# A graph layer on one core: rows of the transposed copy, what is gathered with them, and how w is sorted

## The chip, the cores and the metric

One NeuronCore of a Trainium2 chip runs the whole program. The metric is the device time of one execution in microseconds, lower is better. A core has TensorE (matrix products into PSUM), VectorE, ScalarE and GpSimd (elementwise work) and SyncE, which here only issues transfers. SBUF is the memory on the chip, HBM the one beside it; 16 DMA engines move data between them.

## The reference

```python
h = maximum(layernorm(x), 0)                 # x: 2048 x 128
XW = h @ W                                   # W: 128 x 128
s_col = XW @ a[0, :128];  s_row = XW @ a[0, 128:]
Z = leaky_relu(s_row[:, None] + s_col[None, :], 0.01)
den = exp(Z)                                 # 2048 x 2048
num = adj @ den                              # adj: 2048 x 2048, f32, about 1% filled
att = where(num != 0, den / num, 0)
out = x + adj @ (att @ XW)
```

## The kernel before

`den` is not built as a matrix of exponentials of 2048 x 2048 sums. With the leaky slope, `den[i, j]` is either `exp(s_row[i] + s_col[j])` or its 0.01 power, by the sign of the sum. The kernel sorts the columns j by `s_col` (rank 0 to 2047) and cuts the sorted order into T = 16 blocks of 128. For a block J, each node i is either wholly on one side, or its own border falls into the block. What lies wholly on one side is summed up front in two rows per block, the "carries"; only the nodes whose border falls into the block need their own row. These nodes are packed into "slot steps" of R = 126 node rows and 2 carry rows. There are S = 32 steps, enough for the worst case; each block has at least one, and the steps left over at the end are empty. `w` is `exp(0.99 s_col + shift)`; a slot's coefficient for a column is `relu(gp * w + np)`, with two numbers gp and np for each slot.

Stages, in order:

1. x is loaded and normalised; adj is loaded in 16 tiles of 128 rows into `ring` (SyncE, L245), and TensorE turns each tile (`turn_adj`, L361, four groups of four transposes), ScalarE copying the result to `big` (`copy_turned`, L605). `big` holds the transpose in two halves h (columns of 1024).
2. VectorE computes each node's rank (L815, L818), then the places of nodes in slots: `member_ext`, `carry_w` (weights of the carries), `place`, `node_step`, `in_step`, `pick_lo`, `pick_hi`, `pick_row` (L895). TensorE's pick (L491) gives `slot_idx` (L914), the row number of each slot in HBM. Rank one-hots `lo_hot` (ScalarE, L655 and L658) and `sort_in` (GpSimd, L312) give w and the node numbers in sorted order in one product in f32 (L485). ScalarE copies w to `w_sorted` (L672); TensorE spreads it over the partitions in four quarters (L502) and ScalarE copies these to `w_bc` (L675).
3. SyncE stores the transposed copy to HBM, as `adj_t[h]`, in 8 pieces a half (`store_piece`, L247). A row of `adj_t` has HX = 1026 elements, 4104 bytes: 1024 of adj's column and the node's gp and np. Row 0 is a row of zeros, rows 1 to 2048 are the nodes, then 32 carry rows. Half 0 goes out as soon as tiles 0 to 7 are in place and SyncE has issued the loads; half 1 follows once tile 15 is copied, piece k after slot step 2k - 1. Behind half 0's pieces `xw` is stored in rows of 512 bytes (L257). ScalarE stores the carries (`store_carries`, L662) in four transfers.
4. GpSimd gathers, step by step (`gather`, L320; issue on L331), the 128 rows of a slot step by `slot_idx` into one of 8 half slots of `ring`; an empty slot has index 0 and fetches the row of zeros. Gathers 6 and 7 need the ring place of tile 15 free. All gathers wait for half 0's store, the carries' store and `slot_idx`. Sixteen gathers of xw rows (L316) are interleaved, one behind every second gather from step 8.
5. For each of the 64 slot steps g (32 for each half) ScalarE builds the coefficients `den_now` (`den`, L677 to L687) from `w_bc` and the two numbers at the end of the gathered row; TensorE multiplies (`slots`, L508, L520), and VectorE adds the result into `big` (`add`, L928). The order is written out by hand: DEN_LEAD = 3 coefficients ahead, tile 15 turned after step 2 (`H1_TURN`), the second half's carries in steps 5 to 12 (`H1_CARRIES`, L471), from step 16 on an inverse (ScalarE, L700 to L704), a scale (VectorE, L937) and an att (L945) per block, from step 21 the products with xw (`product`, L531), every second step in half 0. TensorE runs its queue in this order.
6. The products are turned, multiplied by adj (reloaded in its transposed form from `adj_t`, L267) in L551, turned, added to x and stored.

ScalarE's coefficient waits for its gather, since gp and np come with the row:

```python
act.wait_ge(gathered[k], 16 * (g // HALF_RING + 1))
J = nc.scalar.value_load(block_int[0:1, s:s + 1], min_val=0, max_val=T - 1)
nc.scalar.activation(den_now[:, k, :], w_bc[:, bass.ds(J * P, P)], ACT.Relu,
                     bias=half_slots[k][:, H + 1:HX], scale=half_slots[k][:, H:H + 1])
```

Of the kernel before, what the change touches and what calls it, by code (L numbers as in the profile page):

```python
# [21 lines left out]
P = 128  # L22
# [3 lines left out]
CH = 512  # L26
# [8 lines left out]
def build_gnn(nc, x, adj, w, a, out):  # L35
# [26 lines left out]
    DEN_LEAD = 3  # L62
# [6 lines left out]
    HX = H + 2  # L69
    ROWS = 1 + N + 2 * T  # L70
    FIRST_CARRY = 1 + N

    H1_TURN = {2: T - 1}
# [19 lines left out]
    with ExitStack() as ctx:  # L93
# [5 lines left out]

        adj_t = [nc.dram_tensor(f"adj_t{h}", (ROWS, HX), F32, kind="Internal").ap() for h in range(2)]  # L100
        adj_t_rows = [v[1:1 + N, :].rearrange("(t p) i -> p t i", p=P) for v in adj_t]
# [3 lines left out]

        big = sb("big", [P, T, 2 * HX])
        ring = sb("ring", [P, RING, 2 * HX])
# [6 lines left out]
        half_slots = [ring[:, k // 2, k % 2 * HX:(k % 2 + 1) * HX] for k in range(HALF_RING)]  # L114

        def half_of(h, t, first=0, n=H):
            return big[:, t, h * HX + first:h * HX + first + n]

        x_sb = reg_w[:, :].rearrange("p (t f) -> p t f", f=P)
        lo_hot = reg_w[:, :].rearrange("p (t r) -> p t r", r=P)  # L120
        pick_row = reg_sq[:, 0:T * P // 2].bitcast(BF16).rearrange("p (t r) -> p t r", r=P)
        pick_lo, pick_hi = [reg_sq[:, T * P // 2 + k * T * S // 2:T * P // 2 + (k + 1) * T * S // 2].bitcast(BF16).rearrange(
            "p (t s) -> p t s", s=S) for k in range(2)]
# [9 lines left out]
        def temp(*shape):  # L133
# [14 lines left out]
        w_aug = sb("w_aug", [P, FA])  # L148
# [3 lines left out]
        node = sb("node", [P, T])  # L152
        prow = sb("prow", [P, 1])
        prow_one = sb("prow_one", [P, 1])
        row_flag = sb("row_flag", [P, 4])
        carry_consts = sb("carry_consts", [2 * T, 2])
# [4 lines left out]
        gp_nat = sb("gp_nat", [P, T])  # L161
        w_nat = sb("w_nat", [P, T])
        w_sorted = sb("w_sorted", [P, T])
# [23 lines left out]
        in_step = den_now[:, 2:4, :].rearrange("p a b -> p (a b)").bitcast(BF16).rearrange("p (a b) -> p a b", b=S)  # L187

        before_short, ones_wide = [den_now[:, 0, k * P // 2:(k + 1) * P // 2].bitcast(BF16) for k in range(2)]
        no_row = den_now[0:6, 2:4, :].rearrange("p a b -> p (a b)")[:, 0:HX // 6]  # L190
# [3 lines left out]
        sort_in = reg_sq[:, 3 * N // 4:N].rearrange("p (t n) -> p t n", n=2 * T)  # L194
# [12 lines left out]
        names = """ld_x ld_w ld_a ident_zero consts tri_ok zeros_ok w_turned w_turned_sb wa_done wa_sb std_ok var_ok  # L207
            norm_ok h_turned h_sb xw_done xw_sb col_done row_done col_sb row_sb adj_turned adj_sb dve_step compared_ok
            later_counted max_ok top_spread shift_ok nat_ok exps_ok row_exp_ok values_ok w_clamped xw_stored xw_ok rank_ok lo_ok lo_square_ok
            lo_hot_ok sort_in_ok sorted_done sorted_ok node_sorted_ok w_inv_ok goes_on_ok bound_in_ok bound_done in_block_done place_done  # L210
            shorts_ok consts_ok consts_stored member_ok hit_ok weights_ok carry_done carry_sb_ok pick_ok pick_done slots_ok w_bc_done w_bc_ok den_ok num_done num_added
# [3 lines left out]
        (ld_x, ld_w, ld_a, ident_zero, consts, tri_ok, zeros_ok, w_turned, w_turned_sb, wa_done, wa_sb, std_ok, var_ok,  # L215
         norm_ok, h_turned, h_sb, xw_done, xw_sb, col_done, row_done, col_sb, row_sb, adj_turned, adj_sb, dve_step,
         compared_ok, later_counted, max_ok, top_spread, shift_ok, nat_ok, exps_ok, row_exp_ok, values_ok, w_clamped,
         xw_stored, xw_ok, rank_ok, lo_ok, lo_square_ok, lo_hot_ok, sort_in_ok, sorted_done, sorted_ok, node_sorted_ok, w_inv_ok, goes_on_ok, bound_in_ok,
# [17 lines left out]
        def _(sp):  # L236
# [10 lines left out]
            def store_piece(h, k):  # L247
                t = k * PIECE_T
                sp.dma_start(adj_t_rows[h][:, t:t + PIECE_T, :],  # L249
                             big[:, t:t + PIECE_T, h * HX:(h + 1) * HX]).then_inc(adj_t_stored[h], 16)  # L250
# [97 lines left out]
        def _(pe):  # L348
# [147 lines left out]
            for c in range(C):  # L496
                if c == 1:
                    pe.wait_ge(carry_sb_ok, 1)
# [508 lines left out]
```

## Time and profile before

| | |
|---|---|
| time, median of 3 runs | 390.33 us (389.86 to 391.07) |
| the profiled execution: its own time / its span | 389.18 / 387.4 us |
| TensorE busy | 322.6 us, 83% |
| VectorE / ScalarE / GpSimd busy | 218.9 / 190.2 / 89.2 us |
| moved by DMA | 89.85 MB, mean 232 GB/s |

The span is the profiled part of one execution; its own time is 1.8 us longer. PE is TensorE's matrix unit and PEld its weight loads, DVE is VectorE, ACT ScalarE, POOL GpSimd, SP SyncE; a name with q (SPq, ACTq, POOLq) is the engine's queue of instructions that issue transfers. A product in f32 takes two passes, so that each is recorded twice. "idle before <-" names what ended an engine's waiting.

### The profile page before, as it was taken

The numbers are of one execution on the slowest core, as the hardware profiler recorded it, in microseconds if no ns is written. First come the engines' busy times: TensorE is split into PE (matmuls) and PEld (weight loads), VectorE is DVE, ScalarE is ACT, GpSimd is POOL, SyncE is SP. The second block draws the span as 40 slices with busy tenths as digits, with TensorE's granted clock in tenths as the row PEclk, the third lists the DMA queues.
The fourth block names the chain that finished last, engine by engine and source line by source line (L and its number), as shares of the span: only waits on it lengthen the run. The fifth ranks groups of instructions, "written<-read, shape, count | busy, mean of one in ns | idle before, by whom it ended". The sixth has DMA issues, their size and how long they took to land.

```text
span 387.4 us, 4565 instructions
## 1 busy us (share of the span) xinstructions
PE 322.6 (83%) x1435; PEld 164.8 (43%) x1435; DVE 218.9 (57%) x328; ACT 190.2 (49%) x291; POOL 89.2 (23%) x100
## 2 busy tenths in 40 slices
PE   7999879940494885549999999999989969998995
PEld 2797866840241322113444444443434334443442
DVE  3979689400051333436899999999999970001011
ACT  1628978110240112129998878849999960001100
POOL 2000001001536433433577443434100000000000
PEclk9999998885598999996999999999999989999998
DMA  7957999999749999993789988887584711113012
GB/s 265 415 196 269 376 386 259 239 214 227 280 172 307 293 315 322 346 335 138 253 291 329 304 298 298 296 281 266 180 311 134 245 55 54 56 54 108 0 51 57
DMA packets 26899, 89.85 MB, mean 232 GB/s; under 512 B 2670, under 2 KB 7164, under 8 KB 24828
## 3 DMA queue, kind: packets, MB, share of 16 engines
q1 hardware_dynamic: 16644, 54.63, 44.6%
q0 software_dynamic: 9728, 34.67, 27.1%
q10 hardware_dynamic: 504, 0.27, 0.3%
q8 instruction: 11, 0.18, 0.2%
q14 instruction: 12, 0.10, 0.1%
HBM read 70.39 MB, written 19.18 MB: 231 GB/s over the span
## 4 chain that ended last, share of the span: by engine, by line
PE 57%; DMA 25%; DVE 6%; ACT 4%; issue 3%; SPq 2%; ACTq 1%; POOL 0%; DVEq 0%; POOLq 0%
PE ps L520 22%; PE ps L551 15%; PE ps L531 13%; DMA ring<-adj_t,slot_idx 13%; DMA adj_t<-big 9%; PE ps L358 3%; SPq L249 2%; ACT big L610 2%; DMA adj_t<-reg_sq 2%; DMA reg_w<-in_x 2%; DVE big L928 1%; DVE reg_w L779 1%; PE ps L403 1%; PE ps L412 1%; PE ps L420 1%
## 5 line engine op out<-in xcount | busy, mean ns | idle before, releaser
L520 PE MATMUL ps<-ring,den_now 128*128 128x512 f32 x256 | 127.4, 629 | 46.1 <-ACT den_now L686 43.2
L928 DVE SCALAR_TENSOR_TENSOR big<-big,goes_on,ps 128x1024 f32 x64 | 81.8, 1278 | 77.8 <-PE ps L520 77.5
L520 PEld LDWEIGHTS ps<-ring,den_now 128*128 128x128 f32 x256 | 47.2, 198 | 118.1 <-issue 83.7
L331 POOL DMA_INDIRECT ring<-adj_t,slot_idx x64 | 65.0, 1015 | 128.3 <-PE ps L520 79.1
L686 ACT ACTIVATE den_now<-reg_w,ring 128x128 f32 x64 | 30.8, 485 | 73.7 <-DMA ring<-adj_t,slot_idx 50.6
L551 PE MATMUL ps<-big,row_bc 128*128 128x512 f32 x128 | 58.0, 608 | 5.0 <-issue 3.7
L531 PE MATMUL ps<-big,table 128*128 128x512 f32 x128 | 60.0, 592 | 0.0
L945 DVE TENSOR_TENSOR big<-reg_n,reg_sq 128x1024 f32<-128x1024 f32 x32 | 39.1, 1221 | 7.0 <-ACT reg_sq L704 7.0
L937 DVE SCALAR_TENSOR_TENSOR reg_n<-row_bc,w_inv,big 128x1024 f32<-128x1024 f32 x32 | 41.0, 1282 | 1.5
L700 ACT ACTIVATE reg_sq<-big 128x1024 f32<-128x1024 f32 x32 | 33.7, 1052 | 16.0 <-DVE big L945 10.8
L551 PEld LDWEIGHTS ps<-big,row_bc 128*128 128x128 f32 x128 | 24.5, 194 | 36.0 <-issue 34.4
L531 PEld LDWEIGHTS ps<-big,table 128*128 128x128 f32 x128 | 24.2, 189 | 30.8 <-issue 30.8
L702 ACT ACTIVATE reg_sq<-reg_sq,eps_col 128x1024 f32<-128x1024 f32 x32 | 36.8, 1149 | 1.0
L610 ACT COPY big<-ps 128x512 f32<-128x512 f32 x64 | 32.6, 612 | 9.0 <-PE ps L358 8.9
L704 ACT ACTIVATE reg_sq<-reg_sq 128x1024 f32<-128x1024 f32 x32 | 33.8, 1057 | 1.0
L358 PE MATMUL ps<-ident,ring 128*128 128x128 f32 x256 | 32.4, 280 | 1.9 <-ACT big L610 1.5
L358 PEld LDWEIGHTS ps<-ident,ring 128*128 128x128 f32 x256 | 29.0, 144 | 3.7 <-issue 2.7
L952 DVE TENSOR_TENSOR row_bc<-ps,p_nat 128x1024 f32<-128x1024 f32 x2 | 2.4, 1222 | 33.6 <-PE ps L540 33.6
L316 POOL DMA_INDIRECT table<-xw_dram,node_sorted x16 | 20.1, 1259 | 4.9 <-issue 4.9
L984 DVE TENSOR_TENSOR ring<-ps,ring 128x512 f32<-128x512 f32 x4 | 2.8, 692 | 28.0 <-PE ps L562 28.0
L710 ACT COPY ring<-ps 128x512 f32<-128x512 f32 x2 | 1.2, 586 | 33.0 <-PE ps L531 33.0
L471 PE MATMUL ps<-big,reg_n 128*32 128x256 f32 x256 | 16.3, 382 | 1.2 <-issue 1.2
(167 smaller groups left out, 187.1 us busy)
## 6 DMA issues: line engine op xcount, KB each, us to landing
adj_t<-big SPq DMA_DIRECT2D x16, 1026.0 KB, 18.7
ring<-in_adj SPq DMA_DIRECT2D x16, 1024.0 KB, 6.9
big<-adj_t SPq DMA_DIRECT2D x32, 512.0 KB, 5.6
xw_dram<-table SPq DMA_DIRECT2D x1, 1024.0 KB, 31.2
ring<-adj_t,slot_idx POOLq DMA_INDIRECT x64, 6.7
out<-ring SPq DMA_DIRECT2D x4, 256.0 KB, 2.3
table<-xw_dram,node_sorted POOLq DMA_INDIRECT x16, 13.3
adj_t<-den_now ACTq DMA_DIRECT2D x4, 32.0 KB, 9.9
```

The source lines that it names most:

```text
L331: nc.gpsimd.indirect_dma_start(out=half_slots[k], out_offset=None, in_=adj_t[h], in_offset=bass.IndirectOffsetOnAxis(ap=slot_idx[:, s:s + ...
L358: last = nc.tensor.transpose(ps[:, C + g, k * P:(k + 1) * P], ring[:, r % RING, t * P:(t + 1) * P], ident[:])
L520: nc.tensor.matmul(ps[:, b + c, :], den_now[:, k, :], half_slots[k][:, c * CH:(c + 1) * CH], start=True, stop=True).then_inc(num_done, 1)
L531: nc.tensor.matmul(ps[:, C + h * HC + c, :], table[:, J, 0:FO], half_of(h, J, c * CH, CH), start=(J == 0), stop=(J == T - 1), skip_group_c ...
L551: last = nc.tensor.matmul(ps[:, c, :], att_sum[:, t, :], half_of(c // HC, t, c % HC * CH, CH), start=(t == 0), stop=(t == T - 1))
L610: nc.scalar.copy(big[:, g * G:(g + 1) * G, first:first + P], ps[:, C + g, :].rearrange("p (k i) -> p k i", k=G)).then_inc(adj_sb, 1)
L700: nc.scalar.activation(sq, half_of(h, J), ACT.Square).then_inc(squared, 1)
L702: nc.scalar.activation(sq, sq, ACT.Ln, bias=eps_col[:, 1:2]).then_inc(logged, 1)
L704: nc.scalar.activation(sq, sq, ACT.Exp, scale=-1.0).then_inc(recip_ok, 1)
L928: V.scalar_tensor_tensor(out=part, in0=part, scalar=goes_on[:, s:s + 1], in1=ps[:, b:b + HC, :].rearrange("p b n -> p (b n)"), op0=ALU.mul ...
L937: V.scalar_tensor_tensor(out=scaled[e % 2], in0=row_bc[:, h * H:(h + 1) * H], scalar=w_inv[:, J:J + 1], in1=half_of(h, J), op0=ALU.max, op ...
L945: V.tensor_tensor(half_of(h, J), scaled[e % 2], squares[e % 2], ALU.mult).then_inc(att_ok, 1)
```

## The change

- A row of `adj_t` has 1024 elements (4096 bytes) and there is no row of zeros and no constants: nodes are rows 0 to 2047, carries follow. `big` and `ring` lose their two extra columns a half.
- gp and np of a slot are no longer gathered. The pick gives three numbers a slot at once (the node, gp, p), in f32: `pick_step` of 96 columns against an f32 `pick_row` in `ring`. VectorE makes `slot_gp` and `slot_np` from it, and ScalarE's coefficient takes them from there and waits for no gather.
- An empty slot gets an index past the end (SKIP = 8192), and the gather has a bounds check that leaves such rows out. Carry rows are always fetched; at steps that do not begin a block their coefficients are 0.
- w is cut on GpSimd into three bf16 parts, and sorted in one bf16 product of 48 columns; VectorE adds the parts. The node numbers are sorted in a product of their own (`node_in`) after the pick.
- The order: the turn of tile 13 before the bound product; tile 15 after step 0; DEN_LEAD 5; two quarters of w spread before the steps, the other two after steps 1 and 2 (`W_BC_AT`), behind a wait of TensorE for all copies of tiles; the exponentials of the row scores after `lo_hot`; row flags at the start of VectorE's queue.

The diff, cut to its core:

```diff
-    DEN_LEAD = 3
+    DEN_LEAD = 5
-    HX = H + 2
-    ROWS = 1 + N + 2 * T
-    FIRST_CARRY = 1 + N
-
-    H1_TURN = {2: T - 1}
+    SKIP = 4 * N
+    WSORT = 3
+
+    H1_TURN = {0: T - 1}
+    W_BC_AT = {1: 2, 2: 3}
...
-        adj_t = [nc.dram_tensor(f"adj_t{h}", (ROWS, HX), F32, kind="Internal").ap() for h in range(2)]
+        adj_t = [nc.dram_tensor(f"adj_t{h}", (N + 2 * T, H), F32, kind="Internal").ap() for h in range(2)]
...
+            nc.gpsimd.tensor_copy(w_split[:, 0, :], w_nat[:]).then_inc(w_part_ok, 1)
...
+            nc.gpsimd.tensor_tensor(w_rest[:], w_nat[:], w_split[:, 0, :], ALU.subtract).then_inc(w_part_ok, 1)
...
+            nc.gpsimd.tensor_copy(w_split[:, 1, :], w_rest[:]).then_inc(w_part_ok, 1)
...
+            nc.gpsimd.tensor_tensor(w_split[:, 2, :], w_rest[:], w_split[:, 1, :], ALU.subtract).then_inc(w_part_ok, 1)
...
+            for k in range(WSORT):
+                nc.gpsimd.tensor_tensor(sort_in[:, k, :, :], wide[:, 0:T, :],
+                                        w_split[:, k, :].unsqueeze(2).broadcast_to((P, T, T)),
+                                        ALU.mult).then_inc(sort_in_ok, 1)
+            pool.wait_ge(lo_hot_ok, 1)
+            nc.gpsimd.tensor_tensor(node_in[:, 0, :, :], wide[:, 0:T, :],
+                                    prow[:].unsqueeze(2).broadcast_to((P, T, T)), ALU.mult).then_inc(node_in_ok, 1)
...
                     out=half_slots[k], out_offset=None, in_=adj_t[h],
-                    in_offset=bass.IndirectOffsetOnAxis(ap=slot_idx[:, s:s + 1], axis=0)).then_inc(gathered[k], 16)
+                    in_offset=bass.IndirectOffsetOnAxis(ap=slot_idx[:, s:s + 1], axis=0),
+                    bounds_check=N + 2 * T - 1, oob_is_err=False).then_inc(gathered[k], 16)
...
+            turn_adj(T - 3)
             pe.wait_ge(bound_in_ok, 1)
             nc.tensor.matmul(ps[:, 1, 0:T], ones[:], bound_in, start=True, stop=True).then_inc(bound_done, 1)
-            turn_adj(T - 3)
...
-                for k, v in enumerate((pick_lo, pick_hi)):
-                    last = nc.tensor.matmul(ps[:, 3, 0:S], pick_row[:, t, :], v[:, t, :],
-                                            start=(t == 0 and k == 0), stop=(t == T - 1 and k == 1))
+                last = nc.tensor.matmul(ps[:, 3, 0:3 * S], pick_row[:, t, :], pick_step[:, t, :],
+                                        start=(t == 0), stop=(t == T - 1))
...
+            pe.wait_ge(sorted_ok, 1)
+            spread_w(0, 2)
+            pe.wait_ge(node_in_ok, 2)
+            pe.wait_ge(slots_ok, 3)
...
+            last.then_inc(node_done, 1)
+            pe.wait_ge(carry_sb_ok, 1)
+            spread_w(1, 0)
             turn_adj(T - 2)
...
                 if g in H1_TURN:
                     turn_adj(H1_TURN[g])
+                if g in W_BC_AT:
+                    pe.wait_ge(adj_sb, T * C)
+                    spread_w(W_BC_AT[g], C + g - 1)
...
-                act.wait_ge(gathered[k], 16 * (g // HALF_RING + 1))
...
                 nc.scalar.activation(den_now[:, k, :], w_bc[:, bass.ds(J * P, P)], ACT.Relu,
-                                     bias=half_slots[k][:, H + 1:HX], scale=half_slots[k][:, H:H + 1]).then_inc(den_ok, 1)
+                                     bias=slot_np[:, s:s + 1], scale=slot_gp[:, s:s + 1]).then_inc(den_ok, 1)
...
+            V.scalar_tensor_tensor(out=carry_w[:, :, 0:T], in0=member_ext[:, :, 0:T], scalar=1.0,
+                                   in1=by_tile(neg_gp[:], T), op0=ALU.subtract, op1=ALU.mult).then_inc(weights_ok, 1)
...
+            for f, v in enumerate((node_skip[:], gp_nat[:], p_nat[:])):
+                V.tensor_tensor(pick_step[:, :, f * S:(f + 1) * S], in_step, by_tile(v, S),
+                                ALU.mult).then_inc(pick_ok, 1)
+            dve.wait_ge(adj_turned, (T - 3) * C)
+            V.tensor_tensor(pick_row, by_tile(place, P), by_block(iota_row, T), ALU.is_equal).then_inc(pick_ok, 1)
+            dve.wait_ge(sorted_done, 1)
+            V.tensor_reduce(w_sorted[:], ps[:, 1, 0:WSORT * T].rearrange("p (k n) -> p n k", n=T), AX_X,
+                            ALU.add).then_inc(sorted_ok, 1)
...
+            V.tensor_tensor(slot_idx[:], block_of[:], ps[:, 3, 0:S], ALU.subtract).then_inc(slots_ok, 1)
+            V.scalar_tensor_tensor(out=slot_gp[:], in0=begins[:], scalar=row_flag[:, 0:1], in1=ps[:, 3, S:2 * S],
+                                   op0=ALU.mult, op1=ALU.add).then_inc(slots_ok, 1)
```

## Rows read from the trace of the kernel before

**Rows 1.** The page: busy time, then TensorE and DMA in 40 slices.

```profile
PE 322.6 (83%) x1435; PEld 164.8 (43%) x1435; DVE 218.9 (57%) x328; ACT 190.2 (49%) x291; POOL 89.2 (23%) x100
...
PE   7999879940494885549999999999989969998995
...
DMA  7957999999749999993789988887584711113012
```

**Rows 2.** Windows: length, PE, PEld, DVE, ACT, POOL busy; clock; DMA share; GB/s.

```profile
60.00:95.00 35.00, 20.77 (x265) 16.79 (x262) 12.06 (x38) 9.30 (x20) 0.00 (x0) 0.79 1.10 230
...
96.00:112.00 16.00, 9.78 (x31) 5.22 (x32) 3.84 (x3) 6.73 (x14) 6.46 (x7) 0.71 0.56 206
...
112.00:174.00 62.00, 39.53 (x190) 14.07 (x188) 21.77 (x17) 8.08 (x19) 28.44 (x31) 0.97 1.03 317
...
182.00:262.00 80.00, 79.93 (x183) 33.39 (x183) 73.06 (x62) 64.84 (x89) 42.27 (x37) 1.00 0.85 291
```

**Rows 3.** The chain that ended last: start us, duration us, what.

```profile
59.96 34.94 DMA adj_t<-big
95.88 4.63 DMA ring<-adj_t,slot_idx
102.22 7.05 PE ps L520 x12
109.27 1.75 PE ps L358 x16
...
181.79 1.96 PE ps L520 x4
...
190.62 1.72 PE ps L520 x4
192.35 1.96 PE ps L520 x4
```

**Rows 4.** Timelines of GpSimd, VectorE and TensorE, 105 to 185 us.

```profile
111.29 0.94 POOL L331 DMA_INDIRECT ring<-adj_t,slot_idx  x1 [8.01 <-PE ps L358]
...
126.53 1.28 DVE L928 SCALAR_TENSOR_TENSOR big<-big,goes_on,ps 128x1024 f32 x1 [8.55 <-PE ps L520]
...
170.72 1.28 DVE L928 SCALAR_TENSOR_TENSOR big<-big,goes_on,ps 128x1024 f32 x1 [1.96 <-PE ps L520]
...
126.24 1.07 PE L471 MATMUL ps<-big,reg_n 128*32 128x256 f32 x16
```

**Rows 5.** DMA view: 50-60, 60-88 (two rows), 93.4-95.9, 112-174 us (two rows).

```profile
DMA packets 694, 3.98 MB, mean 398 GB/s; under 512 B 62, under 2 KB 62, under 8 KB 355
...
DMA packets 1780, 6.31 MB, mean 225 GB/s; under 512 B 153, under 2 KB 281, under 8 KB 1777
...
adj_t<-den_now ACTq DMA_DIRECT2D x4, 32.0 KB, 9.9
...
DMA packets 1443, 0.76 MB, mean 305 GB/s; under 512 B 9, under 2 KB 1435, under 8 KB 1443
...
q0 software_dynamic: 3148, 11.07, 57.3%
...
ring<-adj_t,slot_idx POOLq DMA_INDIRECT x21, 18.9
```

**Rows 6.** Timelines of VectorE and GpSimd ahead of the first gather.

```profile
75.06 0.19 DVE L914 TENSOR_TENSOR slot_idx<-block_of,ps 128x32 uint32<-128x32 f32 x1 [2.65 <-PE ps L491]
...
95.88 1.19 POOL L331 DMA_INDIRECT ring<-adj_t,slot_idx  x1 [36.35 <-DMA adj_t<-big]
```

**Rows 7.** Groups by line and shape: busy us, mean ns, idle before.

```profile
L316 POOL DMA_INDIRECT table<-xw_dram,node_sorted x16 | 20.1, 1259 | 4.9 <-issue 4.9
...
L502 PE MATMUL ps<-ident,w_sorted 128*128 128x128 f32 x32 | 5.4, 347 | 0.0
...
L485 PE MATMUL ps<-reg_sq,reg_w 128*128 128x32 f32 x32 | 3.8, 277 | 0.0
...
L491 PE MATMUL ps<-reg_sq 128*128 128x32 bf16 x32 | 1.0, 179 | 0.0
```

More of the change, by code:

```diff
@@ L161, in build_gnn @@
         gp_nat = sb("gp_nat", [P, T])
+        neg_gp = sb("neg_gp", [P, T])
         w_nat = sb("w_nat", [P, T])
+        w_rest = sb("w_rest", [P, T])
+        w_split = sb("w_split", [P, WSORT, T], BF16)
+        slot_gp = sb("slot_gp", [P, S])
+        slot_np = sb("slot_np", [P, S])
         w_sorted = sb("w_sorted", [P, T])
@@ L482, in _ @@
             pe.wait_ge(lo_hot_ok, 1)
-            pe.wait_ge(sort_in_ok, 2)
+            pe.wait_ge(sort_in_ok, WSORT)
             for t in range(T):
-                last = nc.tensor.matmul(ps[:, 1, 0:2 * T], lo_hot[:, t, :], sort_in[:, t, :],
-                                        start=(t == 0), stop=(t == T - 1))
+                last = nc.tensor.matmul(ps[:, 1, 0:WSORT * T].rearrange("p (k n) -> p k n", n=T), lo_hot[:, t, :],
+                                        sort_in[:, :, t, :], start=(t == 0), stop=(t == T - 1))
             last.then_inc(sorted_done, 1)
@@ L505, in _ @@
                 last.then_inc(w_bc_done, 1)
+            pe.wait_ge(sorted_ok, 1)
+            spread_w(0, 2)
+            pe.wait_ge(node_in_ok, 2)
+            pe.wait_ge(slots_ok, 3)
+            for t in range(T):
+                for k in range(2):
+                    last = nc.tensor.matmul(ps[:, 3, 0:T], lo_hot[:, t, :], node_in[:, k, t, :],
+                                            start=(t == 0 and k == 0), stop=(t == T - 1 and k == 1))
+            last.then_inc(node_done, 1)
+            pe.wait_ge(carry_sb_ok, 1)
+            spread_w(1, 0)
             turn_adj(T - 2)
@@ L635, in exponentials @@
                 act.wait_ge(exps_ok, 3)
-                for h in range(2):
-                    nc.scalar.copy(big[:, :, h * HX + H], gp_nat[:]).then_inc(values_ok, 1)
-                    nc.scalar.mul(big[:, :, h * HX + H + 1], p_nat[:], -1.0).then_inc(values_ok, 1)
+                nc.scalar.mul(neg_gp[:], gp_nat[:], -1.0).then_inc(exps_ok, 1)
             def row_exponentials():
@@ L643, in row_exponentials @@
                                      bias=shift[:, 1:2]).then_inc(row_exp_ok, 1)
-            for r in range(4, T - 3):
+            for r in range(4, T - 2):
                 copy_turned(r)
@@ L666, in store_carries, with copy_w @@
                 for q in range(4):
-                    act.dma_start(adj_t[h][FIRST_CARRY:FIRST_CARRY + 2 * T, q * Q:(q + 1) * Q],
+                    act.dma_start(adj_t[h][N:N + 2 * T, q * Q:(q + 1) * Q],
                                   carry_sb[h][q * 2 * T:(q + 1) * 2 * T, :]).then_inc(carry_stored[h], 16)
             store_carries(0, 0)
-            act.wait_ge(sorted_done, 1)
-            nc.scalar.copy(w_sorted[:], ps[:, 1, 0:T]).then_inc(sorted_ok, 1)
-            for c in range(C):
+            def copy_w(c, bank):
                 act.wait_ge(w_bc_done, c + 1)
-                nc.scalar.copy(w_bc[:, c * CH:(c + 1) * CH], ps[:, 2 - c % 2 * 2, :]).then_inc(w_bc_ok, 1)
+                nc.scalar.copy(w_bc[:, c * CH:(c + 1) * CH], ps[:, bank, :]).then_inc(w_bc_ok, 1)
             def den(g):
@@ L710, in copy_sums @@
                     nc.scalar.copy(sum_t[h][:, c * CH:(c + 1) * CH], ps[:, C + h * HC + c, :]).then_inc(sum_t_part, 1)
-            act.wait_ge(slots_ok, 1)
-            act.wait_ge(w_bc_ok, C)
+            act.wait_ge(slots_ok, 3)
+            copy_w(0, 2)
+            act.wait_ge(w_bc_ok, 1)
+            for g in range(G):
+                den(g)
+            copy_w(1, 0)
+            copy_turned(T - 2)
+            for g in range(G, DEN_LEAD):
+                den(g)
             act.wait_ge(sorted_ok, 1)
-            for g in range(DEN_LEAD):
-                den(g)
-            copy_turned(T - 2)
             e = 0
```

148 lines of the change are left out of this document (71 added, 77 removed).

## The prediction

> **What bounds the kernel now.** I read the page first. TensorE is busy 83% of the span, VectorE 57%, ScalarE 49%; in the 40 slices TensorE has two holes, one in slices 9 to 11 and a shallow one in slices 12 to 18, and over both the DMA row stands mostly at 7 to 9 [rows 1]. The windows say the same by stage [rows 2]: from 182 to 262 us TensorE is busy 79.9 of 80 us at clock 1.00, so that stage is TensorE's own. From 60 to 95 us the DMA engines are full (1.10) at only 230 GB/s, and from 112 to 174 full (1.03) at 317 GB/s, while TensorE works 39.5 of 62 us. Those two stages are where a change of transfers can pay.
>
> The chain names the links [rows 3]. The store of the first half of the transposed copy ends it from 59.96 to 94.90 us; the first gather follows (95.88, 4.63 us), then the coefficient on ScalarE, and slot step 0 starts at 102.22. Step 21, behind which the first product stands, starts at 181.79; from there four steps and two products take 10.56 us (181.79 to 192.35): 2.64 us a step. So steps 0 to 20 take 79.6 us. Thirteen adds in the middle start from 126.53 to 170.72, 3.68 us apart [rows 4], although a step has TensorE for 1.72 us (plus 1.07 with a carry). GpSimd's gathers took 18.9 us median to land in that stage [rows 5].
>
> **The change, part by part.**
>
> *Store of the first half.* Between 60 and 95 us 230 GB/s over 35 us are 8.05 MB: about 7.1 MB of rows of 4104 bytes, then xw's 1 MB in rows of 512. The two kinds can be told apart: from 60 to 88 us, nearly all 4104-byte rows, the engines move 225 GB/s; from 93.4 to 95.9 us, 1,435 of 1,443 packets under 2 KB, it moves 305 GB/s, also writing to HBM [rows 5]. The longer row is the slower one, which a limit on writing as such would not give; what it has and the other lacks is a length and a start that are no multiple of 512 bytes. The loads of 8 KB rows beside the first stores reach 398 GB/s from 50 to 60 us [rows 5]. Bounds for rows of 4096 bytes: from below 398 GB/s (17.8 us, ending at 78), from above no change (94.9). I take 350, between the short rows' 305 and the loads' 398: 7.1 / 0.350 = 20.3 us, last landing at 80.3, 14.6 us earlier.
>
 That is 4% of 35 us, 1.4 us instead of 14.6. It speaks against the change; it is beside the first rival. The trace does not agree with it as the whole cost, since 225 against 305 GB/s is more than 4%.
>
> *What else must be ready at 80.3.* slot_idx is written at 75.06 now, after a wait of 2.65 us for the pick matmuls [rows 6]. In the new order TensorE's sort goes from 32 passes of f32 (3.8 us) to 16 of bf16 (half of the pick's 1.0 us, a little wider: 0.6), and the pick from 1.0 us to 32 passes of f32 (3.8): 4.8 becomes 4.4 [rows 7]. VectorE saves some 1.5 us (one pass over carry_w, the row flags, which move to its idle start, and begins) and pays some 1.6 (one more multiply over 512 elements, one in f32 instead of bf16, and slot_gp, slot_np and the reduce of w_sorted), all of them operations of 0.2 to 0.7 us like the L914 shown. That reduce now waits for the sort (71 us), and behind it in VectorE's queue stand five operations of 3.0 us: 71.2 + 3.0 + 0.7 = 75. So the indices are ready as before, and under the store: 0. GpSimd's four parts of w, three instead of two products and node_in (0.6 to 0.8 us each) end near 66, in an engine that next sits idle for 36 us [rows 6]: 0. If the store hid nothing of this, it would be worth under 2 us either way. The four stores of the carries are issued from 70.9 to 72.6 and landed 9.9 us later in the crowded queue [rows 5]: 82.5 at the latest, some 79 with faster rows. ScalarE must now build w_bc 0 and 1 and four coefficients before the steps: 76.8 + 4 x 1.1 + 0.6 = 82. None of it is later than the gather's landing.
>
> *First step.* Now the store's end to the gather's issue takes 1.0 us, landing 4.6 and the coefficient 1.7 (100.51 to 102.22) [rows 3]. As the coefficient no longer comes with the row, the last goes. Step 0: 80.3 + 1.0 + 4.6 = 85.9 instead of 102.2: 16.3 us, of which 14.6 are the store.
>
> *Steps 0 to 20.* Tile 15 is turned after step 0 instead of step 2, so gathers 6 and 7, which wait for it and now are issued at 111.29 and 112.53, when steps 0 to 5 are nearly through [rows 4], go some 11 us ahead of their steps. TensorE's own work: steps 0 to 4, 5 x 1.72 = 8.6; turn 1.8 [rows 3]; spreading w's last two quarters, moved from under the store onto the path, 8 of 16 column spreads, half of the 32 passes of 5.4 us [rows 7] = 2.7; steps 5 to 12 with carries, 8 x 2.79 = 22.3; steps 13 to 15, 3 x 1.9 = 5.7; steps 16 to 20, where VectorE has two adds, a scale and an att per two steps (5.1 us) and ScalarE an inverse (3.3 us) and two coefficients, at the later pace of 2.64: 13.2. Sum 54.3. Behind the new wait of TensorE for all of adj_sb (after step 1) stand step 2 and the rest; ScalarE copies tile 15 within 2.5 us, under step 1. I add 1.7 us for the half clock at the restart (0.71 as a mean from 96 to 112 us now [rows 2]) and 1.5 us for gathers that land late: 57.5 against 79.6, 22.1 us saved.
>
> *Do the gathers keep up?* The reference's inputs put 1385, 290, 119, 86, 61, 44, 21 ... nodes into the 16 blocks, so 11 + 3 + 14 steps hold nodes and 4 none; steps 0 to 12 still fetch 126 nodes each. Gathers 6 to 17 shrink from 6.3 to 5.1 MB. Queue q0 got 11.07 MB in 62 us (178 GB/s) beside the second half's store [rows 5]: 29 us from about 91, to 120, while step 17 is due near 130. With every row fetched it would be 35 us, to 126. So the skipped rows are worth 0 to 3 us here, and nothing later, where TensorE is full. This is the surprising part: the second stage's gain comes mostly from an earlier head start, not from fewer bytes.
>
> *Issue of the gathers.* One takes 0.94 us [rows 4] and 0.30 lie between; with one of xw every two steps 1.9 us a step, under 2.64. What a bounds check adds no row shows. From below: fewer rows, less time, nothing gained since it is hidden. From above: hidden up to 1.7 us an issue. Nearest row: the other gathers, mean 1.26 us [rows 7]. I take 0.
>
> *The rest.* The four small stores of constants that ScalarE issues at the start, the two copies of values into each half, and the turn of tile 13 now ahead of the bound matmul (in TensorE's idle time while VectorE reduces the ranks) lie beside the loading of adj and the ranks: 0, at most 0.5 us. The second half's store, queued on SyncE behind tile 15's copies, starts some 18 us earlier with everything else, and its pieces wait for steps as before; behind them stand only the reloads. Steps 21 to 63 and the last product have the same matmuls and adds: 0. Reloads of aligned rows end before they are needed.
>
> Sum: 16.3 + 22.1 = 38.4. Span 387.4 - 38.4 = 349.0; the profiled execution's own time was 389.18, 1.8 over its span: 350.8. The median of the runs is 1.15 above that execution: 352.
>
> **The rivals.**
> 1. *The store stays slow* (0.25). Its rate could come from writing 128 rows in parallel, not from the 8 bytes; for it speaks that the first stores beside the loads were no quicker either. Then step 0 starts at 94.9 + 5.6 = 100.5, and the second stage still saves 22: 387.4 - 23.8 = 363.6, with the two surcharges (1.8 + 1.15) 366.5. By the skill's rule above it would be 1.4 us less, 365.
> 2. *Steps 6 to 18 stay at the DMA's pace* (0.10), 3.68 us each, because stores and gathers still fill the engines or because an index out of bounds costs like a fetched row: steps 0 to 5 14 us, 13 x 3.68 = 48, two more 5: 67 instead of 57.5, 361. Against it: the head start above.
> 3. *The bounded gather costs GpSimd several times more* (0.04). It issues 64 gathers and 16 of xw, so 64x + 44 us; above x = 1.7 us it sets the pace, and above 2.9 us the steps end after 309 and the kernel is slower than before: at 3.5 us 64 x 3.5 + 44 = 268, from 81 on, 349 instead of 309, 430. No row but the nearest speaks on it.
> A last 0.01 is that nothing measurable comes of it, gains and losses cancelling.
>
> **How the numbers follow.** My forecast holds 0.61 with own range 344 to 359 (store at 300 to 398 GB/s: +3.5 to -2.5; late gathers 0 to 5; rest 3). Reaching to 372 takes in rivals 1 and 2. 0.3% (1.2 us) is about what a measurement of this kernel tells from no change. Faster 0.95, same 0.01, slower 0.04.
>
> **What the profile after would show.** The DMA row of the store stage at over 300 GB/s and the last store landing near 80 (else rival 1); slot_idx near 75; step 0 near 86; step 21 near 143; adds of steps 5 to 12 2.8 us apart (3.5 or more: rival 2); DMA_INDIRECT near 0.94 us (above 1.7: rival 3); 182 to 309's pattern unchanged, moved 38 us to the left. I would be wrong above all if aligned rows do not write faster, or if something that the store hides today (the carries' landing, ScalarE's coefficients) takes longer than 85 us.

## The result, and the profile after

The changed kernel takes 348.76 us (median; its runs lie from 348.21 to 349.13) and the kernel before, run beside it, 390.41 us (389.86 to 391.07): 0.8928 of the time [0.8905, 0.8951], 41.65 us less. One more execution of the changed kernel took 646.73 us; slow executions like it are left out of the ratios, here and below. The profiled execution's own time is 348.21 us, its span 346.3 us. 352 was predicted, in a range of 343 to 372.

First the page of the kernel after; its columns are those of [rows 1].

```profile
PE 314.2 (91%) x1451; PEld 162.3 (47%) x1451; DVE 220.8 (64%) x328; ACT 189.7 (55%) x287; POOL 96.8 (28%) x107
...
PE   6999886972999999899999999989899599999995
...
DMA  7973999996999993238988643203836211121012
...
DMA packets 26780, 73.53 MB, mean 212 GB/s; under 512 B 6530, under 2 KB 11012, under 8 KB 24708
...
q0 software_dynamic: 9728, 18.37, 15.8%
```

TensorE's shallow hole (slices 13 to 18 of [rows 1]) is gone, and the deep one is less than two slices long instead of three. The engine's own work is hardly changed (314.2 against 322.6 us); what went is time in which it waited. Queue q0 carries 9,728 packets, as before, but 18.37 MB instead of 34.67: a row that isn't fetched stays in the queue as a tiny packet (under 512 bytes there are 6,530 packets now, and were 2,670; in E4 below, which fetches every row, there are 2,562).

The windows of the kernel after, with the columns of [rows 2]: the store of the first half, the restart, the slot steps, and TensorE's own stage.

```profile
62.00:78.00 16.00, 14.24 (x235) 11.55 (x233) 13.34 (x35) 7.03 (x12) 2.04 (x2) 1.00 1.03 412
...
80.00:92.00 12.00, 5.52 (x19) 3.38 (x20) 1.28 (x1) 5.16 (x12) 6.20 (x6) 0.72 0.73 241
...
95.00:125.00 30.00, 30.00 (x182) 12.03 (x181) 14.59 (x12) 8.76 (x19) 18.98 (x20) 1.00 1.02 392
...
141.00:221.00 80.00, 79.92 (x183) 33.48 (x184) 73.11 (x61) 64.28 (x87) 43.20 (x37) 1.00 0.63 211
```

The DMA engines are as full as before (1.03) and move 412 GB/s where 4104-byte rows went at 225 [rows 5], and 392 against 317 GB/s in the slot steps. TensorE is busy in all of 95 to 125 us.

The chain of the kernel after (start, duration, what), to be laid beside [rows 3]:

```profile
60.12 20.70 DMA adj_t<-big
...
81.85 4.50 DMA ring<-adj_t,slot_idx
...
86.48 3.75 PE ps L544 x4
90.23 2.05 PE ps L376 x16
92.29 1.72 PE ps L544 x4
...
102.82 1.00 PE ps L489 x16
103.82 1.91 PE ps L544 x4
105.74 1.00 PE ps L489 x16
...
140.91 1.96 PE ps L544 x4
```

The store ends at 80.82 instead of 94.90, step 0 starts at 86.48 instead of 102.22, and step 21 at 140.91 instead of 181.79. Steps 0 to 20 take 54.4 us instead of 79.6. From step 21 to the end of the span it is 205.4 us, and was 205.6. So the whole gain lies ahead of step 21: 15.7 us up to step 0 and 25.2 us behind it. Between steps 6 and 12 the chain names TensorE alone, 2.92 us a step, where a DMA stood behind the 3.68 us of before.

### The profile page after: what moved, and what is told of

It is laid out like the page before. It is cut to its first block, busy times and chain, and to the rows that moved or that the text cites. A ratio compares the mean times of both kernels' runs of the same rounds, so it can differ in the third digit from the quotient of the medians.

```text
span 346.3 us, 4605 instructions
## 1 busy us (share of the span) xinstructions
PE 314.2 (91%) x1451; PEld 162.3 (47%) x1451; DVE 220.8 (64%) x328; ACT 189.7 (55%) x287; POOL 96.8 (28%) x107
## 2 busy tenths in 40 slices
DMA packets 26780, 73.53 MB, mean 212 GB/s; under 512 B 6530, under 2 KB 11012, under 8 KB 24708
## 3 DMA queue, kind: packets, MB, share of 16 engines
q0 software_dynamic: 9728, 18.37, 15.8%
## 4 chain that ended last, share of the span: by engine, by line
PE 72%; DMA 11%; DVE 7%; issue 3%; ACT 2%; SPq 2%; DVEq 0%; POOLq 0%; ACTq 0%
PE ps L544 32%; PE ps L577 16%; PE ps L557 14%; DMA adj_t<-big 6%; PE ps L376 3%; SPq L254 2%; PE ps L489 2%; DVE big L963 2%; DMA ring<-in_adj 2%; DMA reg_w<-in_x 2%; ACT big L632 1%; DMA ring<-adj_t,slot_idx 1%; DVE reg_w L812 1%; PE ps L421 1%; PE ps L430 1%
## 5 line engine op out<-in xcount | busy, mean ns | idle before, releaser
L544 PE MATMUL ps<-ring,den_now 128*128 128x512 f32 x256 | 122.3, 610 | 11.0 <-DMA ring<-adj_t,slot_idx 6.5
L349 POOL DMA_INDIRECT ring<-adj_t,slot_idx x64 | 70.9, 1108 | 75.0 <-PE ps L544 49.3
L544 PEld LDWEIGHTS ps<-ring,den_now 128*128 128x128 f32 x256 | 45.5, 191 | 77.2 <-issue 76.3
L706 ACT ACTIVATE den_now<-reg_w,slot_np,slot_gp 128x128 f32 x64 | 30.6, 485 | 24.2 <-issue 15.6
L376 PE MATMUL ps<-ident,ring 128*128 128x128 f32 x256 | 31.7, 276 | 3.5 <-DMA ring<-in_adj 2.2
L334 POOL DMA_INDIRECT table<-xw_dram,node_sorted x16 | 18.2, 1138 | 4.9 <-issue 2.7
L730 ACT COPY ring<-ps 128x512 f32<-128x512 f32 x2 | 1.2, 586 | 32.8 <-PE ps L557 32.8
L767 ACT COPY ring<-ps 128x512 f32<-128x512 f32 x4 | 2.3, 586 | 28.9 <-PE ps L577 28.9
## 6 DMA issues: line engine op xcount, KB each, us to landing
xw_dram<-table SPq DMA_DIRECT2D x1, 1024.0 KB, 18.9
```

The lines of the kernel that those rows point to most:

```text
L349: nc.gpsimd.indirect_dma_start(out=half_slots[k], out_offset=None, in_=adj_t[h], in_offset=bass.IndirectOffsetOnAxis(ap=slot_idx[:, s:s + ...
L376: last = nc.tensor.transpose(ps[:, C + g, k * P:(k + 1) * P], ring[:, r % RING, t * P:(t + 1) * P], ident[:])
L544: nc.tensor.matmul(ps[:, b + c, :], den_now[:, k, :], half_slots[k][:, c * CH:(c + 1) * CH], start=True, stop=True).then_inc(num_done, 1)
```

## The experiments

Each is the changed kernel with one edit. They ran on three chips, on which the kernel before took 404.49 us (398.61 to 407.05; E1 to E4), 391.29 (390.02 to 394.58; E5 to E8) and 391.53 (386.32 to 394.70; E9 to E12). Times are medians; ratios are to the kernel before on the same chip. The changed kernel itself was not run again beside them; its 348.76 us belong to the kernel before's 390.41. E1 to E6, E9 and E10 have two executions each, so that differences of 1 to 2 us between them are not settled by the times.

### E1 and E9: rows of 4104 bytes again, all else as changed

```diff
-        big = sb("big", [P, T, N])
+        big = sb("big", [P, T, 2052])
-        adj_t = [... (N + 2 * T, H) ...]
+        adj_t = [... (N + 2 * T, 1026) ...]
-        ring = sb("ring", [P, RING, N])
+        ring = sb("ring", [P, RING, 2052])
```

Two idle elements stand behind each row of a half, in SBUF and in HBM; they are stored and fetched with it.

> The changed kernel with rows of 4104 bytes again (two idle elements behind each half row in SBUF and HBM; everything else as changed, gp and np still picked). Theory, that the shape of the row sets the rate of the store: the first half's store runs at some 225 GB/s again, ends near 95 us, slot step 0 starts near 100.5 and the time is 348.8 + 14 = 363 us. Rival, that the store got faster through something else of the change: store end near 81, 349 to 351 us.

> The kernel of the first experiment once more, on this chip, beside the next one. If that kernel's slow second stage (steps from 6 on 3 to 4.4 us apart and stalls on transfers) belongs to the rows and not to the chip it ran on, it is here again: 365 us or more, and the steps from 6 on over 3.2 us apart. If it was the chip: steps 5 to 12 2.9 us apart, 363 us.

E1 took 393.64 us (ratio 0.9803 [0.9448, 1.0158]), its store lasting 42.83 us; E9, the same kernel on another chip, 382.68 (0.9824 [0.9654, 0.9994]), 36.58 us. Two elements a row take away some four fifths of what the change brings; E1's interval reaches past 1, and that of both leaves open how much is left. The chain and the window of the slot steps of E9:

```profile
60.74 36.58 DMA adj_t<-big
...
98.38 4.49 DMA ring<-adj_t,slot_idx
...
103.01 3.75 PE ps L548 x4
...
173.53 1.96 PE ps L548 x4
...
117.00:150.00 33.00, 26.91 (x165) 9.61 (x164) 12.19 (x10) 7.00 (x15) 15.12 (x16) 0.95 1.03 297
```

Both stages are back: a store at 222 GB/s (62 to 78 us), and steps 6 to 12 lying 3.3 to 5.6 us apart, with the engines full at 297 GB/s, although tile 15 is turned early and empty rows aren't fetched. Steps 0 to 20 take 70.5 us (173.53 - 103.01), where they took 79.6 in the kernel before and 54.4 in the kernel after.

### E10: 4104 bytes in the first half alone

```diff
-        adj_t = [... (N + 2 * T, H) ...]
+        adj_t = [... (N + 2 * T, (1026, H)[h]) ...]
```

The rows of the second half are 4096 bytes, and `big` lies in SBUF as in the kernel after; in E9 a half of `big` was 4104 bytes wide, so that the rows of the second half also began 8 bytes further on in SBUF. The two extra elements of a row of the first half are here the first two of the second half.

> Rows of 4104 bytes in the first half only, the second half stored in rows of 4096. Theory, that a slow store of the second half is what takes the transfers from the gathers: the first half's store ends near 95 us or later, but the steps from 6 on are 2.9 us apart, so some 14 us (or as much as the first store's delay) over 349 and no more. Rival, that the gathers of 4104-byte rows are slow by themselves: the steps are as far apart as in the kernel with both halves at 4104.

It took 364.17 us (0.9349 [0.9180, 0.9517]). Chain and windows of E10:

```profile
59.95 35.62 DMA adj_t<-big
...
101.41 3.75 PE ps L546 x4
...
155.82 1.96 PE ps L546 x4
...
117.00:150.00 33.00, 32.96 (x182) 12.23 (x180) 18.23 (x15) 9.33 (x19) 20.87 (x21) 1.00 0.91 348
```

The store is as slow as in E9, but TensorE is busy in 32.96 of the 33 us in which E9 had it for 26.91, and the steps lie 2.92 us apart. So the ladder is 382.7 (both halves at 4104), 364.2 (second half at 4096: 18.5 us), 348.8 (both: 15.4 us more, of which the store itself is 35.62 - 20.70 = 14.9); the last rung was not measured beside the other two. Of the 18.5 us, 16.1 lie in steps 0 to 20, which take 54.4 us here (155.82 - 101.41), as in the kernel after. What gives them is the shape in which the second half is stored, beside the gathers of these steps. The gathers themselves are not it, since in both kernels they fetch rows of 4104 bytes in these steps. Two things changed in the second half, the length of its rows and where they lie in SBUF, and E10 doesn't part them; E5 bears on that.

### E5 and E6: is it the length, and which?

E5 has rows of 4088 bytes, E6 rows of 4128 (129 x 32) in the first half.

```diff
-        adj_t = [... (N + 2 * T, H) ...]
+        adj_t = [... (N + 2 * T, 1022) ...]                 # E5
+        adj_t = [... (N + 2 * T, (1032, H)[h]) ...]         # E6
```

> The changed kernel with rows of 4088 bytes, packed at 4088 (the last 2 columns of each half are neither stored, gathered nor reloaded, so they hold old values). Theory, that a length that is no multiple of a small unit (an odd 8 bytes) makes a store slow: store end near 95 us or later, 363 us or more. Rival, that it is the length above 4096 bytes: as fast as with 4096, store end near 81, 349 us.

> The changed kernel with rows of 4128 bytes (129 x 32) in the first half only; the second half stays at 4096. Theory, that the odd length is at fault: with a multiple of 32 bytes the store is fast, end near 81 to 82, 349 to 350 us. Rival, that it is the length above 4096 bytes (or a unit above 32): store end at 95 us or later, at least +14, 363 us; the second half's stage stays fast, steps 5 to 12 2.9 us apart.

E5 took 376.04 us (0.9596 [0.9505, 0.9688]), E6 348.86 (0.8902 [0.8816, 0.8989]). The windows from 62 to 78 us, E5 and then E6:

```profile
62.00:78.00 16.00, 13.61 (x191) 9.71 (x184) 11.83 (x26) 5.21 (x6) 2.03 (x2) 0.89 1.09 207
```

```profile
62.00:78.00 16.00, 14.25 (x204) 11.49 (x201) 12.85 (x33) 6.26 (x11) 2.04 (x2) 0.89 1.03 400
```

In the store of the first half, a row eight bytes shorter than 4096 is as slow as one eight bytes longer, and one 32 bytes longer is nearly as fast as 4096. So it is neither a size above 4096 bytes nor a multiple of 512. Of the lengths measured, 4096 and 4128 are multiples of 32 bytes and fast; 4088 and 4104 are not and move at half the rate. The rows stand packed in HBM, so that the distance from one row to the next changes with the length in all of these runs; no run parts the two. The place in SBUF is not at fault here: E5 and E10 leave `big` as it is in the kernel after, and their stores are slow.

The slot steps are another matter. E5 has rows of 4088 bytes in the second half too, and its window of them, to be laid beside those of E9 and E10, is this:

```profile
117.00:150.00 33.00, 33.00 (x189) 13.28 (x188) 15.79 (x14) 9.29 (x20) 20.95 (x22) 1.00 1.04 357
```

TensorE is busy in all of the 33 us, and steps 6 to 12 lie 2.92 us apart. Of the 27.5 us by which E5's span is longer than that of the kernel after, 21.8 lie ahead of step 0 (108.30 instead of 86.48) and 3.1 in steps 0 to 20, nearly all of it ahead of step 21, where TensorE waits 4.61 us for an add instead of 1.57. So an odd length in the second half doesn't starve the steps by itself. What E9 has in the second half and neither E5 nor E10 has is rows longer than 4096 bytes, and rows of `big` that lie 8 bytes off in SBUF; the kernel before has both. Which of these makes the second stage slow, or whether E5's chip would have starved with E9's rows at all, stays open.

### E2 and E3: the same length, another start

Rows of 4096 bytes are stored 8 bytes (E2) or 64 bytes (E3) further on, and gathered and reloaded from the old places, so that the values are displaced by as much.

```diff
+        adj_w = [v.rearrange("r c -> (r c)")[SH:SH + (N + 2 * T) * H].rearrange("(r c) -> r c", c=H) for v in adj_t]
-        adj_t_rows = [v[0:N, :].rearrange("(t p) i -> p t i", p=P) for v in adj_t]
+        adj_t_rows = [v[0:N, :].rearrange("(t p) i -> p t i", p=P) for v in adj_w]
```

SH is 2 elements in E2 and 16 in E3.

> The changed kernel with rows of 4096 bytes that are all stored 8 bytes further on (the gather and the reload read from the old places, so the output is of shifted columns; the work is the same). If the start of a row sets the rate: store end near 95 us, 363 us. If it is the 8 bytes that a row is longer, or the time of the longer row: store end near 81 us, 349 us.

> As before this one, but the stores begin 64 bytes further on (output of shifted columns again). If what counts is a start on a small unit of 64 bytes or less: store end near 81, 349 us. If it is a start on 256 or 512 bytes: between 81 and 95, most likely as slow as with 8 bytes, 363 us.

They took 349.73 and 350.43 us. The windows, E2 and then E3:

```profile
62.00:78.00 16.00, 14.50 (x220) 12.29 (x212) 11.94 (x27) 6.29 (x8) 2.03 (x2) 1.00 1.03 392
```

```profile
62.00:78.00 16.00, 14.44 (x196) 11.57 (x195) 13.04 (x32) 6.77 (x12) 2.33 (x3) 0.89 1.03 396
```

A start off a boundary costs 4 to 5% of the rate (392 and 396 against 412 GB/s, and 413 in E4 on the same chip), under 2 us of the kernel.
### E4: every row fetched

```diff
-SKIP = 4 * N
+SKIP = N + 2 * T - 1
```

> The changed kernel with the index of empty slots inside the table (all of them fetch the last carry row, with coefficients of 0), so each gather moves 128 rows again. Theory of the prediction: worth 0 to 3 us, 349 to 352 us, with step 21 at most 3 us later. Rival, that the second stage ran free because of the bytes saved: adds of the steps from 6 on at 3.5 us or more apart, 358 us or more.

It took 349.47 us (351.08 and 347.86), beside 349.73 and 350.43 of E2 and E3 on the same chip; steps 6 to 12 lie 2.92 us apart. Its queue of gathers:

```profile
q0 software_dynamic: 9728, 34.61, 28.1%
```

16 MB more go over the queue and cost nothing that the times can tell. In the trace, two waits for gathers of together 0.9 us appear around step 18 (136.14 and 138.48 us), and steps 0 to 20 take 55.5 us instead of 54.4. So the skipped rows are worth about 1 us.

### E7: tile 15 turned after step 2 again

```diff
-H1_TURN = {0: T - 1}
+H1_TURN = {2: T - 1}
-W_BC_AT = {1: 2, 2: 3}
+W_BC_AT = {3: 2, 4: 3}
-DEN_LEAD = 5
+DEN_LEAD = 3
```

> The changed kernel with tile 15 turned after step 2 again, w's last quarters after steps 3 and 4, and coefficients 3 ahead. The prediction: the second stage's gain comes mostly from the gathers' head start; then step 6 waits for its gather and the time grows by 8 us or more, 357. Rival: with stores of 4096 bytes the transfers keep up without a head start: +0 to +3 us, 349 to 352.

Tile 15, w's last quarters and the number of coefficients ahead go back together. It took 350.03 us (349.99 to 352.56; 0.8954 [0.8880, 0.9027]), 1.2 us above E6 beside it. From the timelines of GpSimd and TensorE in E7:

```profile
95.61 0.98 POOL L349 DMA_INDIRECT ring<-adj_t,slot_idx  x1 [7.42 <-PE ps L376]
...
105.06 1.96 PE L544 MATMUL ps<-ring,den_now 128*128 128x512 f32 x4 [2.28 <-ACT den_now L706]
```

Step 6 waits 2.28 us. The profile names a coefficient, but step 6's was ready at 96.0; gather 6 is issued at 95.61 behind the turn of tile 15 and lands 9.4 us later, at 105.0, and this is what step 6 waits for. Step 17 waits another 0.23 us for its gather. Steps 0 to 20 take 57.5 us (142.59 - 85.05) instead of 54.4. So beside fast rows the head start of gathers 6 and 7 is worth 1 to 3 us, not some 8 or more.

### E8: the coefficients wait for the gathered row again

```diff
+                act.wait_ge(gathered[k], 16 * (g // HALF_RING + 1))
                 J = nc.scalar.value_load(block_int[0:1, s:s + 1], min_val=0, max_val=T - 1)
                 nc.scalar.activation(den_now[:, k, :]
```

> The changed kernel with each coefficient waiting for its step's gather again (as if gp and np came with the row). The prediction priced this at 1.7 us at step 0 and nothing later: 350.5 us. Rival: ScalarE's queue (copies of tile 15 and of w_bc stand behind the coefficients) is held up too, 4 us or more: 353.

It took 361.32 us (359.52 to 362.08; 0.9214 [0.9140, 0.9288]), 12.5 us above E6 beside it. ScalarE and then TensorE in E8:

```profile
86.18 0.49 ACT L707 ACTIVATE den_now<-reg_w,slot_np,slot_gp 128x128 f32 x1 [10.33 <-DMA ring<-adj_t,slot_idx]
88.38 0.49 ACT L707 ACTIVATE den_now<-reg_w,slot_np,slot_gp 128x128 f32 x1 [1.70 <-DMA ring<-adj_t,slot_idx]
...
91.73 0.49 ACT L707 ACTIVATE den_now<-reg_w,slot_np,slot_gp 128x128 f32 x1 [0.80 <-DMA ring<-adj_t,slot_idx]
92.13 0.56 ACT L690 COPY reg_w<-ps 128x512 f32<-128x512 f32 x1
...
92.75 3.78 PE L544 MATMUL ps<-ring,den_now 128*128 128x512 f32 x4 [14.05 <-ACT reg_w L690]
```

The first coefficient is ready soon after its row (86.67), but step 0 starts at 92.75. In the order of the changed kernel four coefficients stand ahead of ScalarE's copy of w's second quarter; each now waits for its own gather, and behind them stands that copy, without which step 0 can't start. A wait of one row became a wait of four. That is 6.3 of the 12.7 us by which the spans differ (359.0 against 346.3). Steps 1 to 18 then run at the old pace, and 4.9 us more are lost ahead of step 21, where TensorE waits 6.34 us for an add instead of 1.57: ScalarE's first inverse, which stands behind coefficients that wait for their gathers, starts at 144.87 instead of 133.00, and VectorE's att and the adds behind it wait for it.

### E11 and E12: two more edits, and a store held back

The kernel after has two idle stretches with nothing to wait for but the order: TensorE restarts slowly at step 0 (3.75 us for four matmuls that later take 1.7 to 2.0; granted clock 0.72 from 80 to 92 us), and it idles 3.72 us ahead of the last product, which waits for the last add although its first half doesn't read that. E11 puts 24 small matmuls, whose result isn't read, behind the turn of tile 14, and lets the first half of the columns wait for one add less. E12 also holds xw's store back until the fourth gather has landed.

```diff
+            pe.wait_ge(node_sorted_ok, 1)
+            for _ in range(24):
+                nc.tensor.matmul(ps[:, 3, :], lo_hot[:, 0, :], lo_hot[:, 0:G, :], start=True, stop=True)
...
-                    pe.wait_ge(num_added, STEPS)
+                    pe.wait_ge(num_added, STEPS - 1 if c < HC else STEPS)
...
+            sp.wait_ge(gathered[3], 16)      # E12 alone, ahead of xw's store
```

> Better version, two edits on the changed kernel. 24 matmuls of bf16 that nobody reads, behind the turn of tile 14, so that TensorE works while it waits for the first gather: step 0 takes 1.7 to 2.0 us instead of 3.75, -2 us. And the first two banks of the last product wait for 63 adds instead of 64 (they were last used by step 62): TensorE's idle 3.7 us and the slow clock behind it go, -4 to -5 us. Together 342 to 343 us. Rival: VectorE's last adds, scales and atts set the end of that stage anyway, then the second edit gives under 1 us, 347.

> The same two edits, and xw's store (1 MB) issued after gather 3 has landed instead of ahead of the first gather. If xw's rows delay the first gather's landing (4.5 us): another -1 us. Rival: nothing, or a loss, since the store then competes with gathers 4 to 7.

E11 took 341.37 us (339.05 to 343.74; 0.8768 [0.8627, 0.8908]); each of its runs is below each of the changed kernel's. The changed kernel was not run beside it, so that the gain is read from the traces. E11's timeline of TensorE at the two places, and behind it the line of the kernel after that answers to the second:

```profile
85.85 1.95 PE L548 MATMUL ps<-ring,den_now 128*128 128x512 f32 x4 [1.86 <-DMA ring<-adj_t,slot_idx]
...
266.15 7.10 PE L581 MATMUL ps<-big,row_bc 128*128 128x512 f32 x16
```

```profile
271.90 8.67 PE L577 MATMUL ps<-big,row_bc 128*128 128x512 f32 x16 [3.72 <-issue]
```

The 24 matmuls take 5.3 us of the wait; from 80 to 92 us the granted clock is 1.00 instead of 0.72. Step 0 takes 1.95 instead of 3.75 us, and the last product's first sixteen matmuls follow without a gap in 7.10 instead of 3.72 + 8.67 us: 1.8 and 5.3 us, together 7.1 of the 7.3 us by which the spans differ (339.0 against 346.3).

E12 took 344.64 us (343.52 to 344.96; 0.8850 [0.8747, 0.8953]), 3.3 more than E11. GpSimd and TensorE in E12:

```profile
101.60 0.97 POOL L335 DMA_INDIRECT table<-xw_dram,node_sorted  x1 [8.25 <-PE ps L549]
...
113.03 1.96 PE L549 MATMUL ps<-ring,den_now 128*128 128x512 f32 x4 [3.75 <-issue]
```

xw's store is issued at 90.67 and lands at 101.4. The gather of xw waits for it in GpSimd's queue, and the slot gathers wait behind that: gather 9 is issued at 102.87 and lands at 113.0, so that step 9 lacks its rows for 3.75 us. The first gather landed after 4.48 instead of 4.66 us; holding the store back gains nothing there.

## Why the prediction was right, and where it was not

**Store of the first half: right in kind, near in size.** 14.6 us were forecast from a rate of 350 GB/s; the last landing came at 80.82 instead of 94.90, 14.1 us. Two sizes in it were off, and cancelled. The rate was 412 GB/s, above the 398 taken as the most. But the bytes were 8.35 MB (60.12 to 80.82 us), not the 7.1 of the long rows alone, since most of xw's 1 MB goes out before the last long row lands. E1, E5 and E10 show that the row's length, with its distance from the next, did it, and rival 1 is out.

**What the old rows lacked: half right.** The prediction named "a length and a start that are no multiple of 512 bytes". The start is worth 4 to 5% (E2, E3), 512 isn't the unit (E6), and what is left is the length or the distance from row to row that comes with it (E5, E10).

**Ready at 80.3: right.** slot_idx is written at 75.65 (75 forecast), and the carries land after 6.3 us instead of 9.9, before 80. There is little to spare: in E4 the carries land at 82.55, behind the store, and it is they that end the first gather's wait. The issue and the landing of the first gather are as taken, step 0 starts at 86.48 (85.9 forecast).

**Steps 0 to 20: the sum near, its reason wrong.** 22.1 us were forecast and 25.2 measured (57.5 us as a forecast, 54.4 in the trace). The terms of TensorE's own work are near: steps 6 to 12 are 2.92 us apart (2.79 taken for steps 5 to 12), steps 13 to 20 take 16.8 us (18.9 taken), four steps and two products from step 21 cost what they did. The surcharge of 1.5 us for late gathers found no late gather.

The step that failed is the sentence that "the second stage's gain comes mostly from an earlier head start". E10 stores the second half in rows of 4096 bytes again and takes 16.1 us out of steps 0 to 20 (70.5 to 54.4), whereas E7 takes the head start away beside fast rows and loses 1 to 3. From the kernel before to E9, steps 0 to 20 fall from 79.6 to 70.5 us, and these 9.1 us are what all other edits together, the head start among them, gave beside slow rows. The prediction had the second half's store in this stage and said only that it starts earlier; it didn't ask whether the shape of its rows mattered here too. It did: the full engines moved 297 GB/s in E9 and 317 in the kernel before [rows 2], where they moved 392 in the kernel after and 348 in E10 at a share of 0.91, and a gather took 18.9 us to land from 112 to 174 us [rows 5], where the kernel after needs 9.8 from 95 to 141. This is a smaller loss than the half rate of the first store, and E5 shows that the factor can't simply be carried over: its rows of 4088 bytes are as slow in the first store, and starve no step.

**Coefficients: mis-sized.** The end of their wait was worth 1.7 us in the sum. E8 shows 12.5 us in the new order. 1.7 us is the price of one coefficient behind one row [rows 3]; with the wait kept, four of them and a copy stand behind one another ahead of step 0, and the first inverse behind more of them ahead of step 21. The sum wasn't hurt, since the kernel before had another order. So 12.5 us is what the new order would lose without this edit, not what the edit gains over the kernel before.

**Skipped rows and the bound: right.** 0 to 3 us were given to the skipped rows and E4 shows about 1. A bounded gather of a slot step occupies GpSimd for 0.99 us where the trace showed 0.94, rival 3's threshold being 1.7. Rival 2's pace did come back in E1 and E9, with both halves at 4104 bytes, and in no other kernel.

**The rest: right.** 205.4 against 205.6 us from step 21 to the end.

By the spans the sum was 38.4 and came out at 41.1: the store 0.5 less, the way to step 0 0.1 less, the slot steps 3.1 more, the rest 0.2 more. What single edits settle is the shape of the rows, 33.9 us (18.5 + 15.4), the last rung not measured beside the others; on the chip of E1 to E4 it is 43 to 44 us (393.64 against 349.47 to 350.43). The other 8.8 us between the kernel before and E9 (391.5 to 382.7) lie in steps 0 to 20 and come from the coefficients, the order of the turns, the skipped rows and the sort together; these were not taken apart beside slow rows, and the sort in three parts was not tried alone.

## What to carry to other kernels

Before counting bytes, look at the GB/s at which full DMA engines move them, kind of row by kind of row; where one kind is slow, try a length that was fast elsewhere (here the multiples of 32 bytes that were measured, 4096 and 4128), and look at every other transfer of that kind, above all at one that runs beside gathers that TensorE waits for. Measure it there by itself: a kind of row that halves the rate of one stage may cost another stage next to nothing, as in E5, or much, as a kind eight bytes off on the other side did in E9. Where a stage is both starved and badly ordered, one run with only the order put back, and one with only the rows put back, tell what each is worth. Where a wait is for two things, check when the one that the profile names was ready (E7). In a queue served in order, a wait costs what stands behind it, not what it guards.

## What the runs showed of the hardware

**Row length.** With all 16 DMA engines full, stores of rows of 4096 and 4128 bytes went at 392 to 413 GB/s, and stores of rows of 4088 and 4104 bytes at 190 to 240 (62 to 78 us of each kernel). Beside gathers, the engines moved 357 GB/s with rows of 4088 bytes (E5) and 297 with rows of 4104 (E9). Why the odd eight bytes cost half the rate, whether it is the length or the distance from row to row, and whether a multiple of 16 would do, stays open; no run has it.

**The slow rows differ from chip to chip.** The kernel before took 390.4 us on the first occasion and 404.5, 391.3 and 391.5 on the three chips of the experiments, and one kernel with rows of 4104 bytes 393.6 and 382.7 us on two of them, its store 42.83 and 36.58. Kernels with rows of 4096 or 4128 bytes and the order of the change stayed within 348.8 and 350.4 us on the first occasion and on the chips of E1 to E8; on that of E9 to E12 no such kernel ran without a further edit. Each of the three chips was used once, so that the chip and the occasion are not parted.

**VectorE beside GpSimd.** The timeline of both engines in the kernel after; x3 is three operations of 0.62 to 0.80 us, 59.84 to 61.97 us. The last line is the kernel before's, in which the same multiply runs while GpSimd is idle.

```profile
59.84 2.13 POOL L324 TENSOR_TENSOR reg_sq<-reg_n,w_split 128x256 bf16<-128x256 f32 x3 [20.19 <-DVE reg_n L876]
...
60.66 0.83 DVE L888 SCALAR_TENSOR_TENSOR reg_n<-reg_n,neg_gp 128x256 f32<-128x256 f32 x1
...
61.42 0.83 DVE L890 TENSOR_TENSOR reg_n<-reg_n,p_nat 128x256 f32<-128x256 f32 x1
```

```profile
60.05 0.42 DVE L858 TENSOR_TENSOR reg_n<-reg_n,p_nat 128x256 f32<-128x256 f32 x1
```

Two operations over 256 elements take VectorE 0.83 us while GpSimd multiplies, and the second of them 0.42 us when it doesn't. Not every one is held up: another of the same size takes 0.42 us in the same stretch (L886, at 60.31). The Trainium skill (SBUF — State Buffer, SBUF: two separate sides) has the two engines share a pair of ports, which one operation holds to its end; the trace agrees for the two long ones, which last 0.41 us longer, less than one of GpSimd's. It cost nothing here, since slot_idx was ready 5 us before the store's end.
